# One block of programs in place of two: the first batch's load first, the weights converted layer by layer between its steps

### What does this kernel compute?

```python
x = x + layernorm(linear_attention(layernorm(x), Wq, Wk, Wv, Wo))   # 16 heads of 8, causal
h = layernorm(x)
for l in range(2):                                                  # DEPTH
    q, k, v = split(shift_token(h) @ wqkv[l])                       # 128 -> 3 * 512, 8 heads of 64
    q, k = rotary_xpos(l2norm(q) * q_scale[l], l2norm(k) * k_scale[l])
    h = h + local_attention(q, k, v) @ wo[l]                        # windows of 64
    a, g = split((layernorm(shift_token(h)) * lg + lb) @ w1[l] + b1[l])
    h = h + (a * gelu(g)) @ w2[l] + b2[l]
x = x + layernorm(h)
```

### Which lines change?

There is one block. SyncE's program begins with the load of batch 0, then the four small weights and the constants (`load_first`), then the loads of layer 0 and of layer 1 (`load_layer`), then its own 18 start values; every other engine adds the start values of the counters that it raises. `weights_loaded` becomes one semaphore per layer beside `first_loaded`. The conversions are no longer a stage of their own: `halve(l)` on ScalarE and `lower_weights(l)`, `turn_tables(l)` and `turn_masks()` on VectorE are put between steps of batch 0. Steps that need them wait for `weights_ready` of the layer. GpSimd's clears are counted in `zeroed`. Since batch 0 now uses `room` and `hidden` while weights wait to be converted, the raw weights lie in buffers of layer 1 and elsewhere.

```diff
-        setup_const = room[:, 4 * D:4 * D + NSETUP]
+        setup_const = qk_rows[1][:, :, :, :].rearrange("p a w n -> p (a w n)")[:, 0:NSETUP]
+        la_rows = o_cols[1]
...
+        def start_signals(engine, mine):
+            for sig in every:
+                if sig.name.split("_")[0] in mine:
                     for sem in sig.sems:
-                        sp.sem_inc(sem, sig.start())
+                        engine.sem_inc(sem, sig.start())
...
-                for _, st in order["sync"]:
-                    run(st)
+                def load_first():
+                    for n, w in enumerate((wq, wk, wv, wo_la)):
+                        sp.dma_start(la_rows[:, n * D:(n + 1) * D], w).then_inc(first_loaded, 16)
+                    sp.dma_start(const[:, :], consts[:, 0:NCONST]).then_inc(first_loaded, 16)
+
+                def load_layer(l):
+                    done = loaded[l]
+                    sp.dma_start(whole_wqkv[l], wqkv[l]).then_inc(done, 16)
+                    sp.dma_start(whole_w1[l], w1[l]).then_inc(done, 16)
+                    if l == 0:
+                        sp.dma_start(setup_const, consts[:, NCONST:NCONST + NSETUP]).then_inc(done, 16)
...
+                for at, (_, st) in enumerate(order["sync"]):
+                    if at > 0:
+                        run(st)
+                        continue
+                    sp.dma_start(x_in[:, :, :], rows_of(x, st)).then_inc(x_loaded.of(st), 16)
+                    load_first()
+                    for l in range(DEPTH):
+                        load_layer(l)
+                    start_signals(sp, ("x", "out", "v"))
+                    sp.wait_ge(zeroed, ZEROED)
...
                 planned = plan()
+                start_signals(pe, ("pe",))
+                pe.wait_ge(first_loaded, 16 * FIRST_LOADS)
+                for n in range(4):
+                    mm = pe.transpose(bank[0][:, n * D:(n + 1) * D], la_rows[:, n * D:(n + 1) * D], ident)
+                mm.then_inc(turned, 1)
+                pe.wait_ge(la_ready, 2)
                 for _, st in order["tensor"]:
+                    if st.kind == "qkv" and st.n == 0 and st.j == 0:
+                        pe.wait_ge(ready[st.l], READY[st.l])
                     does[st.kind](st, planned[st.name()])
...
+                def halve(l):
+                    act.wait_ge(loaded[l], 16 * LOADS[l])
+                    for whole, halves in ((whole_wqkv[l], wqkv_sb[:, l, :, :]), (whole_w1[l], w1_sb[:, l, :, :])):
+                        act.activation(halves[:, 0, :], whole, ACT.Copy, scale=W_SCALE).then_inc(halved, 1)
+
+                start_signals(act, ("act",))
+                act.wait_ge(zeroed, ZEROED)
...
+                    if st.name() == ("av", 0, NT - 1, 0):
+                        halve(0)
+                    if st.name() == ("ao", 0, 0, 0):
+                        halve(1)
...
+                start_signals(dve, ("dve",))
+                dve.wait_ge(first_loaded, 16 * FIRST_LOADS)
+                turn_linear()
                 for _, st in order["vector"]:
+                    if st.kind == "rope" and st.n == 0 and st.j == 0:
+                        dve.wait_ge(ready[st.l], READY[st.l])
                     run(st)
+                    if st.name() == ("den", 0, 1, 0):
+                        lower_weights(0)
+                    if st.name() == ("mask", 0, 0, 0):
+                        turn_tables(0)
+                        turn_masks()
+                    if st.name() == ("mask", 0, 3, 0):
+                        lower_weights(1)
+                    if st.name() == ("norm_mid", 0, 0, 0):
+                        turn_tables(1)
```

More of the change, by code:

```diff
@@ L463, in plan @@
             return taken
-        setup_const = room[:, 4 * D:4 * D + NSETUP]
+        setup_const = qk_rows[1][:, :, :, :].rearrange("p a w n -> p (a w n)")[:, 0:NSETUP]
+        la_rows = o_cols[1]
         whole_wqkv = [hidden[:, :, :].rearrange("p c n -> p (c n)")[:, 0:3 * INNER],
                       qk_rows[0][:, :, :, :].rearrange("p a w n -> p (a w n)")[:, 0:3 * INNER]]
-        whole_w1 = [room[:, 4 * D + NSETUP + l * 2 * HID:4 * D + NSETUP + (l + 1) * 2 * HID] for l in range(DEPTH)]
@@ new lines, in turn_tables @@
+                def turn_tables(l):
+                    for w, (names, by) in enumerate(((("q_cos", "q_sin"), QK_SCALE), (("k_cos", "k_sin"), 1.0))):
+                        sc = qk_scale[:, l, w, :].rearrange("p (a b) -> p a b", a=2)
+                        for c, name in enumerate(names):
+                            scales = sc[:, ::-1, :] if c else sc
+                            for j in range(NT):
+                                dve.scalar_tensor_tensor(
+                                    out=rope[:, l, 2 * w + c, j * DH:(j + 1) * DH].rearrange("p (a b) -> p a b", a=2),
+                                    in0=cst(name)[:, j * DH:(j + 1) * DH].rearrange("p (a b) -> p a b", a=2),
+                                    scalar=by, in1=scales, op0=ALU.mult, op1=ALU.mult).then_inc(ready[l], 1)
@@ L1310, in run @@
                         does[st.kind](st)
+                for l in range(DEPTH):
+                    pool.memset(k_cols[l][:, :, :], 0.0).then_inc(zeroed, 1)
+                    pool.memset(v_even[l][:, :, :], 0.0).then_inc(zeroed, 1)
+                    pool.memset(h_cols[l][:, :, :], 0.0).then_inc(zeroed, 1)
+                pool.memset(la_vslot[:, :, :, :], 0.0).then_inc(zeroed, 1)
+                pool.memset(minus_half[:, :], -0.5).then_inc(zeroed, 1)
+                start_signals(pool, ("pool",))
+                pool.wait_ge(first_loaded, 16 * FIRST_LOADS)
+                pool.wait_ge(zeroed, ZEROED)
                 for _, st in order["gpsimd"]:
+                    if st.kind == "b2" and st.n == 0:
+                        pool.wait_ge(loaded[st.l], 16 * LOADS[st.l])
                     run(st)
```

117 lines of the change are left out of this document (42 added, 75 removed).

### Where does the old version spend its time?

How to read it: one execution, slowest core, us unless ns; L and a number is a source line. 1 busy time by engine, 2 the same in 40 slices (tenths; PEclk the granted TensorE clock), 3 DMA queues, 4 the chain that set the end, 5 groups by cost and what they waited for, 6 DMA issues and landing times.

```text
span 1889.7 us, 50703 instructions
## 1 busy us (share of the span) xinstructions
PE 1642.0 (87%) x18020; PEld 1145.1 (61%) x18020; DVE 1545.3 (82%) x3727; ACT 1301.0 (69%) x4051; POOL 1240.4 (66%) x1612
## 2 busy tenths in 40 slices
PE   1577889899898989999898989989898998988875
PEld 0344656667665666766676666766666676656543
DVE  3576889888898989988897988889898998977463
ACT  1164778687777778677787868777776867767653
POOL 2273867767676777767675776777676876757451
PEclk9788999999999999999999999999999999999877
DMA  3000110111111100101110011111110010111010
GB/s 114 12 21 18 24 28 14 29 28 27 32 33 32 30 21 21 35 24 32 32 33 26 16 34 27 27 32 32 32 30 21 22 35 24 33 26 32 12 26 23
DMA packets 58131, 54.47 MB, mean 29 GB/s; under 512 B 7538, under 2 KB 42780, under 8 KB 57756
## 3 DMA queue, kind: packets, MB, share of 16 engines
q1 hardware_dynamic: 57884, 51.25, 10.4%
HBM read 13.48 MB, written 8.39 MB: 12 GB/s over the span
## 4 chain that ended last, share of the span: by engine, by line
PE 58%; DVE 13%; ACT 10%; POOL 8%; issue 8%; DMA 1%; POOLq 0%; ACTq 0%; DVEq 0%; SPq 0%
PE bank L719 8%; PE bank L746 6%; PE bank L670 5%; PE bank L758 5%; PE bank L774 5%; ACT probs L928 4%; PE bank L785 4%; PE bank L731 4%; PE bank L814 4%; PE bank L825 3%; PE bank L686 3%; POOL qk_rows L1281 3%; POOL qk_rows L1278 3%; PE bank L740 3%; DVE x_res L1007 2%
## 5 line engine op out<-in xcount | busy, mean ns | idle before, releaser
L928 ACT ACTIVATE probs<-bank,s_low 128x128 f32<-128x128 f32 x1024 | 359.3, 383 | 25.5 <-DVE s_low L1157 24.8
L1291 POOL TENSOR_TENSOR probs<-probs,s_rden 128x512 f32<-128x512 f32 x256 | 260.8, 1039 | 137.2 <-DVE s_rden L1166 136.6
L1278 POOL TENSOR_TENSOR qk_rows<-qk_rows,qk_tmp 128x512 f32<-128x512 f32 x256 | 329.6, 1287 | 12.9 <-DVE qk_tmp L1145 11.8
L1281 POOL TENSOR_TENSOR qk_rows<-qk_rows,qk_rnorm 128x512 f32<-128x512 f32 x256 | 271.0, 1059 | 20.1
L719 PE MATMUL bank<-wqkv_sb,h_cols 128*128 128x512 f16 x1152 | 275.7, 384 | 8.3 <-DVE h_cols L1119 3.7
L928 ACT ACTIVATION_READ_ACCUMULATOR probs<-bank,s_low 128x1 f32 x1024 | 229.5, 224 | 0.0
L1157 DVE TENSOR_REDUCE s_low<-bank 128x4 f32<-128x512 f32 x256 | 164.0, 681 | 70.2 <-PE bank L746 70.1
L840 ACT ACTIVATE probs_t<-bank 128x512 f32<-128x512 f32 x256 | 140.3, 596 | 99.9 <-PE bank L758 99.4
L1108 DVE TENSOR_TENSOR room<-bank,const 128x512 f32<-128x512 f32 x256 | 159.5, 683 | 43.3 <-PE bank L670 42.3
L719 PEld LDWEIGHTS bank<-wqkv_sb,h_cols 128*128 128x128 f16 x1152 | 111.2, 99 | 135.9 <-issue 14.3
L1142 DVE TENSOR_TENSOR qk_rows<-bank,rope 128x512 f32<-128x512 f32 x256 | 173.5, 678 | 11.1 <-POOL qk_rows L1281 8.8
(11 more groups left out here) (139 smaller groups left out, 3711.6 us busy)
## 6 DMA issues: line engine op xcount, KB each, us to landing
v_even<-v_rows SPq DMA_DIRECT2D x224, 128.0 KB, 2.3
x_in<-in_L_attn_x SPq DMA_DIRECT2D x16, 256.0 KB, 3.4
kept_rows<-x_in SPq DMA_DIRECT2D x16, 256.0 KB, 2.3
x_back<-kept_rows SPq DMA_DIRECT2D x16, 256.0 KB, 2.8
out<-x_back SPq DMA_DIRECT2D x16, 256.0 KB, 2.8
room<-in_constants SPq DMA_DIRECT2D x1, 1024.0 KB
hidden<-in_L_ffn_wqkv SPq DMA_DIRECT2D x1, 768.0 KB
qk_rows<-in_L_ffn_wqkv SPq DMA_DIRECT2D x1, 768.0 KB
```

Source lines behind the costliest of these rows:

```text
L928: act.activation(probs[st.l][:, n, :], bank[b[half]][:, c * P:(c + 1) * P], ACT.Exp, bias=s_low[st.l][:, a, n:n + 1], accum_out=s_sum[st.l ...
L1278: pool.tensor_tensor(rows(w), rows(w), qk_tmp[l][:, w, :], ALU.add).then_inc(pool_qk.of(st), 1)
L1281: pool.tensor_tensor(heads64(rows(w)), heads64(rows(w)), qk_rnorm[l][:, a, w * HEADS:(w + 1) * HEADS].unsqueeze(2).to_broadcast([P, HEADS, ...
L1291: pool.tensor_tensor(probs[l][:, mine, :], probs[l][:, mine, :], s_rden[l][:, a, mine].unsqueeze(2).to_broadcast([P, PAIRS, P]), ALU.mult) ...
```

### How fast was the old version?

| | us |
|---|---|
| median of three runs | 1889.21 |
| lowest, highest run | 1885.3, 1892.0 |
| the profiled execution | 1891.67 |
| its span, first to last instruction | 1889.7 |

### Faster or slower?

Faster: a run takes 0.65% less time than it did.

| | before | after |
|---|---|---|
| median, us | 1888.82 (6 runs) | 1877.01 (6 runs) |
| lowest, highest run, us | 1885.3, 1894.13 | 1875.1, 1878.79 |
| the profiled execution, us | 1891.67 | 1875.1 |
| its span, us | 1889.7 | 1873.3 |

The changed kernel takes 0.9935 of the time, with a 95% interval from 0.9917 to 0.9953: 11.8 us less by the medians, where 16.3 us were forecast. The profiled execution gives just the forecast (1875.1 us for 1875.4, span 1873.3 for 1873.4). That agreement is luck: the profiled execution of before lies 2.9 us over its median of the table, that of after 1.9 us under its own. Only the medians are to be explained.

The account below looks back on a forecast made before the run. The prediction took one chain from the first batch's late start (37.65 us) as the bound: -17.6 + 1.28 + 0 = -16.3 us, from 1889.2 to 1872.9 us; own range 1868 to 1877 us, 8 in 10 1865 to 1879.5 us.

Parts of the forecast that it names:

- The counter holds the start: Batch 0's start: VectorE waits for x_loaded's start value behind 39 SyncE issues, starting at 20.05 us, 17.6 us earlier.
- the counter is not what holds the start: VectorE begins once GpSimd is free, ln_in's statistics starting at 8.3 us: 1861.2 us in all, chance 0.03.
- The table load on the path: ScalarE's first table load, now right before y_cols and behind the transposes, adds 1.28 us to the path.
- The moved pieces hidden: Six conversion pieces on ScalarE and VectorE, moved into idle gaps of batch 0, all fit and cost 0.
- The rival of conversions that aren't hidden: The six gaps close as the order round them changes; 14.6 us come back, 1887.5 us, chance 0.05.
- The tightest place: VectorE behind the first mask: layer 0's tables and casts, 3.0 us, delay phi of tile 2, hidden with 0.2 us to spare.
- The clock: TensorE's granted clock in the first batch can shift between 2.4 and 1.2 GHz, giving 1864.1 to 1878.8 us.
- the first rival: TensorE's first matmuls run at 1.2 GHz after idling, adding 5.94 us: 1878.8 us, chance 0.10.
- the 24 to 34 us that the prediction named: Stretch of the changed profile where a granted clock other than 1.00 would show TensorE's first matmuls at 1.2 GHz.

### Why was the prediction right, and where it was off?

The direction, the range and the mechanism of the start held. The forecast of 1872.9 us was 4.1 us under the median of 1877.01 us, which lies just outside the forecast's own range (1868 to 1877 us). It lies inside the range for 8 in 10 (1865 to 1879.5 us) because of room that was left for the clock, not for what was missed; that is luck. Of the two terms that were off, one had the wrong size and one was put at 0 by a wrong argument.

- **The counter holds the start**: right, at 21.48 us. With the start value earlier, `ln_stats_in` is at 8.53 us; the rival "the counter is not what holds the start" is refuted. That its 8.3 us come out nearly, once the counter is out of the way, is luck: it took them from GpSimd's clears, and what `ln_stats_in` follows is VectorE's two copies. The term was mis-sized by 1.43 us, since the issue rate of the earlier trace rows was carried over to another set of loads: 1.24 us are the later end of the issues (21.19 us in place of 19.95), the rest lies between that and `ln_stats_in` (0.29 us in place of 0.10). Over these kernels it was 0.52 to 0.57 us an issue, the start values taken off, always above the 0.493 us of before.
- **The table load on the path, +1.28 us**: right, by the row before `y_cols` and by the 1.28 us that went when it was taken off. The drain of about 1380 ns that the Trainium skill's page "ScalarE: Activation LUTs", section "What ACT_TABLE_LOAD costs", gives isn't seen here either: `y_cols` starts at 27.93 us, 0.01 us behind the load's end.
- **The moved pieces hidden, 0**: this step failed. Each piece was held against the gap of its own engine, and there all six fit: VectorE still stood idle for 3.49 us ahead of mask 0 with the conversion in that gap. But the gap of VectorE was time in which GpSimd worked for TensorE on what mask 0 waits for, name TensorE as what ended it, and in the gap of 3.71 us VectorE's conversion stopped GpSimd. The cost is 2.35 us. The gap of VectorE was wide enough, and the chain through it got longer. The rival of conversions that aren't hidden (14.6 us) had the place but not the way: it looked for a gap shorter than its piece, and none was.
- **The tightest place**, tables and casts behind mask 0, "0.2 us to spare": it was late by a little. TensorE waited 0.30 us for `phi` of tile 2, and mask 1 starts without idle time behind it. The lead at mask 1 is larger than at mask 0, 12.58 us against 12.12, so nothing measurable was lost. Layer 1's low halves had 0.48 us to spare ahead of `ln_stats_attn`.
- **The clock**: the first rival didn't come about. The first transposes take 1.09 us (1.12 us in the earlier trace rows) after 17.78 us of idling. The slow stretch came one tile earlier, just behind the 24 to 34 us that the prediction named. TensorE's timelines, of before and then of after (the same two transposes of `phi`, tile 0):

```profile
49.04 0.49 PE L645 MATMUL bank<-la_phi,const 128*128 128x128 f32 x2 [1.92 <-DVE la_phi L1079]
```
```profile
34.37 0.79 PE L611 MATMUL bank<-la_phi,const 128*128 128x128 f32 x2 [1.58 <-DVE la_phi L1064]
```

  It cost at most 0.2 us between `y_cols` and mask 0 (2.55 us of loss there, less 2.35 us of hold), and the lead grew again by 0.7 us up to the second load of x.

The sum with the measured terms is -16.17 + 1.28 + 0.2 (a second small delay up to `y_cols`: 16.17 - 14.67 = 1.50) + 2.55 - 0.7 = -12.8 us, the lead at the second load of x; the medians give -11.8 us, and the 1 us between the two is less than the medians can tell (their interval, 0.9917 to 0.9953, is 6.8 us wide).

### What carries over to other kernels?

When a program waits on counters that need a start value, that addition belongs ahead of any queue of DMA issues on its engine: here one line in the wrong place kept landed data waiting for 13 us. A piece that is moved into a gap of VectorE must be held against what GpSimd does in that gap, not only against the gap, if the piece has two inputs in SBUF or runs at double rate; the row to look at is the one of GpSimd that feeds what VectorE waits for. And a lead is read by subtracting the starts of the same event in both traces, batch by batch; the difference of two profiled spans was off by 4 us here.

### What did the runs show of the hardware that was not expected?

- A GpSimd instruction of 0.41 us takes 2.76 us when VectorE starts a pair of instructions with two SBUF inputs each (1.74 and 0.86 us) just ahead of it, and 1.61 us with two one-input ones at double rate; reductions of equal length leave it at 0.41 us, and so does a product with one input in PSUM. It ends 0.26 us after VectorE's last.
- The same goes the other way: VectorE's `la_den` (L1083), 0.17 us when it runs alone, takes 0.92 us while GpSimd's product of 1.04 us runs beside it. Timelines of VectorE and GpSimd, kernel after, and then all instances of the VectorE line (as above):

```profile
57.95 0.92 DVE L1083 TENSOR_SCALAR la_den<-la_den 128x16 f32<-128x16 f32 x1
```
```profile
57.81 1.04 POOL L1277 TENSOR_TENSOR room<-la_qk_cols,const 128x512 f32<-128x512 f32 x1 [1.69 <-ACT la_qk_cols L814]
```
```profile
L1083 DVE TENSOR_SCALAR la_den<-la_den x64: 174/607/1280, 36.1 to 1624.0; 128x16 f32<-128x16 f32 x64
```

  It ends at 58.87 us, 0.02 us behind GpSimd's. It is no exception: 49 of the 64 instances take 0.5 us or more, and each of these starts while a GpSimd product of 1.04 or 1.27 us runs, and it ends 0.02 to 0.04 us behind that. The kernel before has the same (174/680/1284 ns), so it takes no part in the difference. No run here varied it.
- A DMA issue on SyncE that mostly takes 0.43 us took 0.96 and 2.13 us in the changed kernel, while the DMA engines were more than 0.9 busy; in before, with engines as busy, the longest took 0.88 us. So a queue's length can't be had from a count of issues alone; what makes an issue that long stays open.
- The granted clock of a window can miss a low stretch. The windows of after from 30 to 50 us say 1.00, while TensorE's rows there have the durations of the low level (0.79 us for the pair that takes 0.49 at the high one). Windows of TensorE, kernel after:

```profile
30.00:40.00 10.00, 7.15 (x18) 1.00 0.00 1
40.00:50.00 10.00, 5.73 (x40) 1.00 0.00 0
```

  With the early table load alone the window from 40 to 45 us says 0.50, and the scores of tile 0 take 2.09 us there as they do here. Rows are the surer sign.
